# Attention in a four-layer kernel: how GpSimd and TensorE share the row sums of the softmax

## The chip, the cores and the metric

The kernel runs on one core of one Trainium2 chip. The metric is the time of one execution on the device, in microseconds (us). The engines are called PE (TensorE), DVE (VectorE), ACT (ScalarE), POOL (GpSimd) and SP (SyncE, which here only issues transfers).

## The reference

Four layers follow each other on a tensor x of 4 x 128 x 64 x 64 (batch, channels, height, width): attention, a binarised convolution, a state-space layer and a linear attention. The change lies in the first one, which is, in short:

```
xn   = group_norm(x, 8 groups)
q, k, v = split(qkv_w @ xn + qkv_b)          # 4 heads of 32 channels, 4096 positions
attn = softmax(q^T k / sqrt(C))              # 4096 x 4096 for each batch and head
out  = proj_w @ (attn @ v) + proj_b + xn
```

## The kernel before

The attention takes 4 batches one after the other, in each 4 heads, in each 8 chunks of 512 query positions: 128 chunks. In a chunk the 4096 keys are 32 tiles of 128, taken as 16 pairs. Keys lie on the partitions, queries along the columns.

For each pair PE computes two tiles of scores (`pair_scores`, L570) into PSUM, and ACT takes the exponential of both at once, 128x1024 (L508), into one of the eight buffers of `probs`. PE then multiplies the tiles with v in eleven slots (`slot`, L574): each of the first ten slots takes three tiles in three strips of 32 columns (L584), and with a fourth strip, a single column of ones (L585), sums one of its three tiles over the keys. The last slot takes tiles 30 and 31, and its ones column takes `prob_sums`, a tile in which POOL has added up all the other tiles of the chunk (L371). So the denominators of the softmax are ten tiles summed on PE and 22 tiles added on POOL. `SUMMED` lists POOL's tiles (L201): those with e % 3 != 2, and tiles 30 and 31. POOL makes 21 adds of 128x512 a chunk, each of which waits for the one before it.

The order on every engine is written out by hand. `slot_at` says behind which pair a slot stands on PE: slots 0 to 8 in the same chunk, slot 9 behind the start of the next chunk, slot 10 behind pair 2 of the next chunk (`slot_late`). PE runs its queue strictly in that order, and between the scores it issues blocks of scores for the next chunk's row maxima (L548), which go through a ring of three PSUM banks and are reduced by DVE (L399). Slot 10 waits for POOL's sum (`sum_done`, L579). Behind slot 10, ACT copies the accumulated rows out of PSUM (L491), between its third and fourth exponential. Behind pair 10 ACT also makes three copies (L486) for the next head's q and k.

ACT may overwrite a buffer of `probs` when PE's slot and POOL's add that read it are done; `slot_of` (L282) and `last_of` (L281) give their numbers. `prob_sums` has two buffers, by the parity of the chunk.

Of the kernel before, what the change touches and what calls it, by code (L numbers as in the profile page):

```python
# [8 lines left out]
ALU = mybir.AluOpType  # L9
# [6 lines left out]
CH = 512  # L16
# [49 lines left out]
ET = HW // 128  # L66
PAIRS = ET // 2
# [130 lines left out]

SLOTS = 11
NP = 8  # L200
SUMMED = [e for e in range(ET) if e % 3 != 2 or e >= 3 * (SLOTS - 1)]  # L201
ADDS = len(SUMMED) - 1
BANKS = 3


# [47 lines left out]
def attention(nc, X, t):  # L253

    with ExitStack() as ctx:
        sem = lambda n: ctx.enter_context(nc.semaphore(n))
        sb = lambda n, s, dt=F32: ctx.enter_context(nc.sbuf_tensor(n, s, dt))
# [3 lines left out]
        KS = [sb(f"k_stack{i}", [128, HW], F16) for i in range(2)]  # L261
        VS, VN = sb("v_tiles", [128, HEADS, ET, HD]), sb("v_next", [128, ET, HD])
        P = sb("probs", [128, NP, 2, CH])
        PA = sb("prob_sums", [128, 2, CH])
        AO = sb("att_out", [128, HW])
        OS, RS = sb("out_sums", [128, CH]), sb("recip_rows", [HD, CH])
        M8 = sb("block_max", [128, DT, CPB])
# [2 lines left out]
        S, A, O = pst("scores", [128, 4, CH]), pst("ring", [128, BANKS, CH]), pst("out_acc", [128, CH])  # L270
# [4 lines left out]
        b_mm, exp_done, pv_done, sum_done, o_copied = sem("b_mm"), sem("exp_done"), sem("pv_done"), sem("sum_done"), sem("o_copied")  # L275
# [2 lines left out]
        LAST = CPB - 1  # L278
        cols = lambda c: bass.ds(c * CH, CH)
        rows = lambda h: slice(HD * h, HD * h + HD)  # L280
        last_of = lambda p: max(i for i, e in enumerate(SUMMED) if e // 2 <= p)  # L281
        slot_of = lambda p: (2 * p + 1) // 3  # L282
        slot_at = {3: (0,), 4: (1,), 6: (2,), 7: (3,), 9: (4,), 10: (5,), 12: (6,), 14: (7,), 15: (8,)}
        slot_late = {0: (9,), 2: (10,)}
# [52 lines left out]
        def batches(eng, batch, tallies):  # L337
            with counted_loop(eng, B - 1, *tallies) as b:
                batch(b, True)
            batch(B - 1, False)  # L340

        def heads(eng, chunk, tallies):

            for h in range(HEADS):
                chunk(h, 0, 0, (h - 1, LAST) if h > 0 else None)
                with counted_loop(eng, (LAST - 1) // 2, *[(x, 2 * k) for x, k in tallies(h)]) as turn:
                    chunk(h, turn * 2 + 1, 1, (h, turn * 2))
                    chunk(h, turn * 2 + 2, 0, (h, turn * 2 + 1))
                chunk(h, LAST, 1, (h, LAST - 1))
# [3 lines left out]
        @block.gpsimd  # L353
        def _(pool):
            for i, (what, v) in enumerate(((KS[0][96:128, :], MROW), (KS[1][96:128, :], MROW))):
                nc.gpsimd.memset(what, v).then_inc(ready, 1)
                pool.wait_ge(ready, i + 1)
            pool.wait_ge(primed, 1)
            ex, pv, sm = Tally(2), Tally(SLOTS), Tally(ADDS)

            def batch(b, more):
                def chunk(h, c, q, before):
                    for i, e in enumerate(SUMMED[1:]):
                        if i == 0:
                            pool.wait_ge(pv_done, pv.value())
                        if i == 0 or e // 2 != SUMMED[i] // 2:
                            pool.wait_ge(exp_done, ex.value(e // 2 + 1))
                        if i > 0:
                            pool.wait_ge(sum_done, sm.value())
                        src = lambda k: P[:, (k // 2) % NP, k % 2, :]  # L370
                        nc.gpsimd.tensor_tensor(PA[:, q, :], src(0) if i == 0 else PA[:, q, :], src(e), ALU.add).then_inc(sum_done, 1)  # L371
                        sm.n += 1
                    ex.n += PAIRS
                    pv.n += SLOTS

                heads(pool, chunk, lambda h: [(ex, PAIRS), (pv, SLOTS), (sm, ADDS)])

            batches(pool, batch, [(ex, PAIRS * CHUNKS), (pv, SLOTS * CHUNKS), (sm, ADDS * CHUNKS)])

        @block.vector  # L380
        def _(dve):

            for s, k in ((ring_free[0], 1), (ring_free[1], 1), (ring_free[2], 1), (exp_done, 2), (pv_done, 2 * SLOTS), (sum_done, ADDS), (o_copied, 1), (primed, 1)):
                nc.vector.memset(M4[:, 0:1], 0.0).then_inc(s, k)
# [89 lines left out]
        def _(act):  # L474
            act.wait_ge(ready, 2)
            act.wait_ge(primed, 1)
            bm, pv, sm, lns, rc = Tally(), Tally(2 * SLOTS), Tally(ADDS), Tally(), RingCount()
            nc.scalar.preload_act_table_set("natural_log_exp_and_others")
# [20 lines left out]
            def batch(b, more):  # L499
                def chunk(h, c, q, before):  # L500
                    lay = lay_of(h, c, more)
                    for j in range(PAIRS):
                        if j % 2 == 0:
                            p = (j + 1) % NP + (NP if j < NP else 0)
                            act.wait_ge(pv_done, pv.value(slot_of(p) + 1 - (SLOTS if j < NP else 0)))
                            act.wait_ge(sum_done, sm.value(last_of(p) - (ADDS if j < NP else 0)))
                        act.wait_ge(b_mm, bm.next())
# [23 lines left out]
        def _(pe):  # L531
# [3 lines left out]
            exf, ex, sm, oc = Tally(), Tally(2), Tally(ADDS), Tally(1)  # L535
# [38 lines left out]
            def slot(k, h, q, ago):  # L574
                first, final = k == 0, k == SLOTS - 1
                if first:
                    pe.wait_ge(o_copied, oc.value())
                if final:
                    pe.wait_ge(sum_done, sm.value(ADDS - ago * ADDS))  # L579
                e = 3 * k  # L580
                pe.wait_ge(exp_done, ex.value((e + 1 if final else e + 2) // 2 + 1 - ago * PAIRS))
                prob = lambda e: P[:, (e // 2) % NP, e % 2, :]
                for g in range(2 if final else 3):
                    nc.tensor.matmul(O[HD * g:HD * g + HD, :], VS[:, h, e + g, :], prob(e + g), start=first, stop=(k == SLOTS - 1 - g // 2))  # L584
                nc.tensor.matmul(O[96:97, :], t.ones[:, 0:1], PA[:, q, :] if final else prob(e + 2), start=first, stop=final).then_inc(pv_done, 1)  # L585

            def finish(lay, j, h, c):

# [7 lines left out]
            def batch(b, more):  # L596
                def chunk(h, c, q, before):
# [3 lines left out]
                    for k in slot_late[0] if before else ():  # L601
                        slot(k, before[0], 1 - q, 1)
# [3 lines left out]
                    for j in range(PAIRS):  # L606
# [14 lines left out]
                        for k in slot_late.get(j, ()) if before and j > 0 else ():  # L621
                            slot(k, before[0], 1 - q, 1)
                        if j == COPY and before:
                            oc.n += 1
                        for k in slot_at.get(j, ()):
                            if not before and k == 0:
                                pe.wait_ge(v_ready, vr.next())
                            slot(k, h, q, 0)
# [813 lines left out]
def program(nc, d, out):  # L1442
    with ExitStack() as ctx:
        X = ctx.enter_context(nc.sbuf_tensor("x_all", [128, N], F32))
        with ExitStack() as l0:
            sb = lambda n, s, dt=F32: l0.enter_context(nc.sbuf_tensor(n, s, dt))
            t = Kept()
            t.qk_w = sb("qk_w", [128, HEADS, 128])
            t.qk_full = sb("qk_full", [128, 256])
            t.v_w = sb("v_w", [128, 128])  # L1450
            t.proj_w = sb("proj_w", [128, 128])
            t.qk_b = sb("qk_b", [128, HEADS])
            t.ident = sb("ident", [128, 128])
            t.ident16 = sb("ident16", [128, 128], F16)
            t.sel = sb("sel", [97, 2 * HD])
            t.ones = sb("ones_sq", [128, HD])
            t.qk_scale = sb("qk_scale", [128, 4])
            t.out_b = sb("out_b", [128, 1])
            setup_attention(nc, d, X, t)
            attention(nc, X, t)  # L1460
        binary_conv(nc, d, X)
        mamba(nc, d, X)
        linear_attention(nc, d, X, out)
# [74 lines left out]
```

## Time and profile before

| what | us |
|---|---|
| median of 3 runs | 6782.48 (6773.97 to 6786.59) |
| the profiled execution | 6779.3 |
| its span, from the first to the last instruction | 6777.4 |
| PE busy over the span | 5814.1 (86%) |
| DVE busy | 5406.2 (80%) |
| POOL busy | 4800.1 (71%) |
| ACT busy | 3991.0 (59%) |

The busy times are averages over four layers that work quite differently. The attention fills about the first 4200 us. A timeline of one engine gives, for each instruction or run of equal instructions, its start, its length and, in brackets, the idle time ahead of it and what ended that. The granted clock is that of PE, as a share of 2.4 GHz; 0.50 is 1.2 GHz.

### The profile page before, as it was taken

Reading aid. Unit: us, or ns where it says so; the run is one execution under the profiler, and the core shown is the slowest. Engines: PE = TensorE matmul, PEld = TensorE weight load, DVE = VectorE, ACT = ScalarE, POOL = GpSimd, SP = SyncE. Lnnn points to the kernel's source line nnn. Section 1 sums busy time; section 2 is a strip of 40 time slices with the busy share of each in tenths; the row PEclk is TensorE's granted clock in tenths of the full one; section 3 lists DMA queues with packets and bytes.
Section 4 is the critical chain, followed back from the end, with each engine's and each line's share of the span. In section 5 each row is a group of like instructions: output and inputs, shape, how many; then the busy total and the mean of one; then the engine's idle time right before and its main releaser. Section 6 shows DMA issues by size and latency. Waiting matters only on the chain. (4 is left out here: it accounts for less than half of the span.)

```text
span 6777.4 us, 91490 instructions
## 1 busy us (share of the span) xinstructions
PE 5814.1 (86%) x24940; PEld 1859.7 (27%) x24940; DVE 5406.2 (80%) x6675; ACT 3991.0 (59%) x4755; POOL 4800.1 (71%) x3312
## 2 busy tenths in 40 slices
PE   5999998999999999999999998577878787878768
PEld 2222222222222222222222222222323232323235
DVE  7777777777777777777777775599999999999986
ACT  3666665666666666666666666355555555555533
POOL 3888877888877888877888887066666666666651
PEclk8999999999999999999999999799888888888899
DMA  1000000000000000000000000133333333333321
GB/s 54 0 1 1 0 1 1 0 1 1 0 1 1 0 1 0 0 1 0 0 1 0 0 1 7 35 127 123 125 125 124 123 122 123 125 125 124 125 79 50
DMA packets 80620, 293.21 MB, mean 43 GB/s; under 512 B 6741, under 2 KB 8704, under 8 KB 79872
## 3 DMA queue, kind: packets, MB, share of 16 engines
q1 hardware_dynamic: 78988, 289.68, 12.5%
q8 instruction: 110, 1.80, 0.1%
q14 instruction: 126, 1.03, 0.0%
q10 hardware_dynamic: 1396, 0.70, 0.0%
HBM read 279.87 MB, written 10.49 MB: 43 GB/s over the span
## 5 line engine op out<-in xcount | busy, mean ns | idle before, releaser
L371 POOL TENSOR_TENSOR prob_sums<-prob_sums,probs 128x512 f32<-128x512 f32 x2560 | 3255.9, 1272 | 627.5 <-ACT probs L508 456.6
L399 DVE TENSOR_REDUCE block_max<-ring 128x1 f32<-128x512 f32 x4096 | 2602.6, 685 | 678.6 <-PE ring L548 671.3
L508 ACT ACTIVATE probs<-scores,qk_scale 128x1024 f32<-128x1024 f32 x2048 | 2204.8, 1111 | 1319.2 <-PE scores L570 1214.1
L1177 POOL TENSOR_TENSOR l_state_c<-l_state,l_bc_rows 128x1024 f32<-128x1024 f32 x512 | 1205.9, 2355 | 843.9 <-DVE l_state L1148 843.9
L548 PE MATMUL ring<-k_stack,q_stack 96*128 96x512 f16 x4096 | 1572.0, 390 | 158.3 <-DVE k_stack L410 115.9
L584 PE MATMUL out_acc<-probs,v_tiles 128*32 128x512 f32 x8192 | 1497.1, 609 | 84.1 <-POOL prob_sums L371 78.9
L570 PE MATMUL scores<-q_stack,k_stack 98*128 (+1 forms) x4096 | 1410.7, 385 | 37.5 <-DVE xn_batch L452 9.2
L965 PE MATMUL l_y_acc<-l_state_c,l_ident 128*128 128x512 f32 x2048 | 1090.4, 669 | 298.8 <-POOL l_state_c L1177 298.3
L585 PE MATMUL out_acc<-probs,ones_sq 128*1 128x512 f32 x2560 | 1315.0, 595 | 0.0
L1148 DVE TENSOR_TENSOR_SCAN l_state<-l_decay,l_h_in 128x1024 f32<-128x1024 f32 x512 | 1169.4, 2284 | 20.4 <-ACT l_decay L1062 8.0
L1062 ACT ACTIVATE l_decay<-l_delta,l_A 128x504 f32<-128x504 f32 x1024 | 661.1, 704 | 482.4 <-DVE l_state L1148 478.7
L548 PEld LDWEIGHTS ring<-k_stack,q_stack 96*128 (+1 forms) x4096 | 397.4, 97 | 1668.3 <-issue 633.4
L965 PEld LDWEIGHTS l_y_acc<-l_state_c,l_ident 128*128 128x128 f32 x2048 | 410.5, 211 | 966.3 <-POOL l_state_c L1177 493.2
L1135 DVE TENSOR_TENSOR l_h_in<-l_bc_rows,l_delta_x 128x1024 f32<-128x1024 f32 x512 | 628.9, 1228 | 24.7 <-DVE l_delta_x L1113 6.6
L570 PEld LDWEIGHTS scores<-q_stack,k_stack 98*128 98x128 f16 x4096 | 385.1, 99 | 674.6 <-ACT probs L508 246.4
L584 PEld LDWEIGHTS out_acc<-probs,v_tiles 128*32 128x32 f32 x8192 | 212.7, 108 | 553.6 <-issue 256.8
L980 PE MATMUL l_y_acc<-l_xc,l_skip_diag 128*128 128x512 f32 x128 | 120.6, 1098 | 169.4 <-DVE l_y_gated L1118 169.4
L930 PE MATMUL l_front<-l_x_norm,l_taps 128*128 128x512 f32 x512 | 232.2, 595 | 2.2 <-DVE l_x_norm L1099 2.2
L371 POOL TENSOR_TENSOR prob_sums<-probs 128x512 f32<-128x512 f32 x128 | 162.7, 1271 | 98.1 <-ACT probs L508 97.6
L1167 POOL TENSOR_TENSOR l_log_rest<-l_one_plus,l_vec 128x1024 f32<-128x1024 f32 x32 | 60.5, 1891 | 170.4 <-ACT l_one_plus L1042 170.4
L486 ACT ACTIVATE k_stack<-ring,qk_b 32x512 f32 (+1 forms) x256 | 173.9, 679 | 3.3
L420 DVE CAST q_stack<-ring 2x512 f32 (+1 forms) x128 | 89.2, 697 | 99.1 <-PE ring L563 99.1
(219 smaller groups left out, 3871.4 us busy)
## 6 DMA issues: line engine op xcount, KB each, us to landing
l_bc_rows<-l_bc_dram SPq DMA_DIRECT2D x256, 1024.0 KB, 5.2
x_all<-in_x SPq DMA_DIRECT2D x4, 2048.0 KB, 15.0
out<-out_tile SPq DMA_DIRECT2D x32, 256.0 KB, 2.0
l_bc_dram<-l_bc_rank SPq DMA_DIRECT2D x32, 64.0 KB, 1.6
conv_wt<-in_l_wt SPq DMA_DIRECT2D x1, 576.0 KB, 4.4
conv_wr<-in_l_wr SPq DMA_DIRECT2D x1, 576.0 KB, 4.8
qk_w<-in_qk_w ACTq DMA_DIRECT2D x1, 256.0 KB
l_w_in<-in_l_w_in SPq DMA_DIRECT2D x1, 256.0 KB
```

Source lines behind the costliest of these rows:

```text
L371: nc.gpsimd.tensor_tensor(PA[:, q, :], src(0) if i == 0 else PA[:, q, :], src(e), ALU.add).then_inc(sum_done, 1)
L399: nc.vector.reduce_max(M8[:, n % DT, n // DT:n // DT + 1], bank, AX.X).then_inc(free, 1)
L508: nc.scalar.activation(P[:, j % NP, :, :], S[:, 2 * (j % 2):2 * (j % 2) + 2, :], ACT.Exp, scale=t.qk_scale[:, 1:2]).then_inc(exp_done, 1)
L548: m = nc.tensor.matmul(bank, QS[nh % 2][0:96, bass.ds(nc_ * CH + (n % DT) * 128, 128)], KS[nh % 2][0:96, (n // DT) * CH:(n // DT + 1) * CH ...
L570: m = nc.tensor.matmul(S[:, 2 * (j % 2) + i, :], KS[h % 2][0:98, e * 128:(e + 1) * 128], QS[h % 2][0:98, cols(c)], start=True, stop=True)
L584: nc.tensor.matmul(O[HD * g:HD * g + HD, :], VS[:, h, e + g, :], prob(e + g), start=first, stop=(k == SLOTS - 1 - g // 2))
L585: nc.tensor.matmul(O[96:97, :], t.ones[:, 0:1], PA[:, q, :] if final else prob(e + 2), start=first, stop=final).then_inc(pv_done, 1)
L965: m = nc.tensor.matmul(PY[:, v % DH, :], ident[:], HC[:, v % RING, k, :], start=False, stop=(v // DH == GR - 1 and k == SG - 1))
L1062: e = nc.scalar.activation(by_token(DA[:, v % RING, k, :])[:, :, 1:], by_token(DEL[:, v % DH, :])[:, :, 1:], ACT.Exp, scale=Am[:, n:n + 1])
L1135: nc.vector.tensor_tensor(HB[:], rows, DTX[:, h, :].unsqueeze(1).to_broadcast([128, SG, CH]), ALU.mult).then_inc(hb_done, 1)
L1148: nc.vector.tensor_tensor_scan(flat(HS[:, v % RING]), flat(DA[:, v % RING]), flat(HB[:]), 0.0, ALU.mult, ALU.add).then_inc(scanned, 1)
L1177: nc.gpsimd.tensor_tensor(HC[:, v % RING], HS[:, v % RING], rows, ALU.mult).then_inc(hc_done, 1)
```

## The change

POOL no longer adds single tiles but whole pairs, 128x1024, into a `prob_sums` of double width, and in the end folds the two halves into one, 128x512. PE's ones columns take both tiles of five pairs (1, 4, 7, 10 and 13) in the first ten slots, still one tile for each slot; POOL takes the other eleven pairs with ten wide adds. `last_of` follows the new order of the adds, and the last slot's ones column reads the folded half.

```diff
-SUMMED = [e for e in range(ET) if e % 3 != 2 or e >= 3 * (SLOTS - 1)]
-ADDS = len(SUMMED) - 1
+BY_PE = [1, 4, 7, 10, 13]
+ONES_AT = [2 * p + i for p in BY_PE for i in range(2)]
+POOLED = [p for p in range(PAIRS) if p not in BY_PE]
+ADDS = len(POOLED)
...
-        PA = sb("prob_sums", [128, 2, CH])
+        PA = sb("prob_sums", [128, 2, 2, CH])
...
-        last_of = lambda p: max(i for i, e in enumerate(SUMMED) if e // 2 <= p)
+        last_of = lambda p: max(1, max(i for i, x in enumerate(POOLED) if x <= p))
...
-                    for i, e in enumerate(SUMMED[1:]):
+                    for i, p in enumerate(POOLED[1:]):
                         if i == 0:
                             pool.wait_ge(pv_done, pv.value())
-                        if i == 0 or e // 2 != SUMMED[i] // 2:
-                            pool.wait_ge(exp_done, ex.value(e // 2 + 1))
+                        pool.wait_ge(exp_done, ex.value(p + 1))
                         if i > 0:
                             pool.wait_ge(sum_done, sm.value())
-                        src = lambda k: P[:, (k // 2) % NP, k % 2, :]
-                        nc.gpsimd.tensor_tensor(PA[:, q, :], src(0) if i == 0 else PA[:, q, :], src(e), ALU.add).then_inc(sum_done, 1)
+                        nc.gpsimd.tensor_tensor(PA[:, q], P[:, 0] if i == 0 else PA[:, q], P[:, p % NP], ALU.add).then_inc(sum_done, 1)
                         sm.n += 1
+                    pool.wait_ge(sum_done, sm.value())
+                    nc.gpsimd.tensor_tensor(PA[:, q, 0, :], PA[:, q, 0, :], PA[:, q, 1, :], ALU.add).then_inc(sum_done, 1)
+                    sm.n += 1
...
-                nc.tensor.matmul(O[96:97, :], t.ones[:, 0:1], PA[:, q, :] if final else prob(e + 2), start=first, stop=final).then_inc(pv_done, 1)
+                nc.tensor.matmul(O[96:97, :], t.ones[:, 0:1], PA[:, q, 0, :] if final else prob(ONES_AT[k]), start=first, stop=final).then_inc(pv_done, 1)
```

## Rows read from the trace of the kernel before

**Rows 1.** The page's 40 slices of the span: PE busy in tenths, granted clock.

```profile
PE   5999998999999999999999998577878787878768
...
PEclk8999999999999999999999999799888888888899
```

**Rows 2.** POOL's timeline: start, us, engine, line, operation, count [idle before].

```profile
607.17 5.38 POOL L371 TENSOR_TENSOR prob_sums<-prob_sums,probs 128x512 f32<-128x512 f32 x4 [0.41 <-ACT probs L508]
...
2267.54 1.27 POOL L371 TENSOR_TENSOR prob_sums<-probs 128x512 f32<-128x512 f32 x1
...
2278.89 9.35 POOL L371 TENSOR_TENSOR prob_sums<-prob_sums,probs 128x512 f32<-128x512 f32 x7 [1.14 <-ACT probs L508]
2289.11 9.37 POOL L371 TENSOR_TENSOR prob_sums<-prob_sums,probs 128x512 f32<-128x512 f32 x7 [0.87 <-ACT probs L508]
2298.44 1.27 POOL L371 TENSOR_TENSOR prob_sums<-probs 128x512 f32<-128x512 f32 x1
...
4169.81 27.77 POOL L371 TENSOR_TENSOR prob_sums<-prob_sums,probs 128x512 f32<-128x512 f32 x20
```

**Rows 3.** ACT's timeline, in the same stretches.

```profile
605.90 2.35 ACT L508 ACTIVATE probs<-scores,qk_scale 128x1024 f32<-128x1024 f32 x2 [1.90 <-PE scores L570]
...
2284.72 1.11 ACT L508 ACTIVATE probs<-scores,qk_scale 128x1024 f32<-128x1024 f32 x1 [2.02 <-PE scores L570]
...
2287.81 2.12 ACT L508 ACTIVATE probs<-scores,qk_scale 128x1024 f32<-128x1024 f32 x2
2290.46 3.36 ACT L508 ACTIVATE probs<-scores,qk_scale 128x1024 f32<-128x1024 f32 x3 [0.54 <-PE scores L570]
```

**Rows 4.** PE's timeline: slot 10, the scores of pair 10, and longer waits.

```profile
602.24 0.39 PE L548 MATMUL ring<-k_stack,q_stack 96*128 96x512 f16 x1 [2.29 <-DVE k_stack L410]
...
613.62 0.62 PE L584 MATMUL out_acc<-probs,v_tiles 128*32 128x512 f32 x2
...
2267.63 0.62 PE L584 MATMUL out_acc<-probs,v_tiles 128*32 128x512 f32 x2 [0.42 <-POOL prob_sums L371]
...
2284.30 0.38 PE L570 MATMUL scores<-q_stack,k_stack 98*128 x1
...
2298.54 0.62 PE L584 MATMUL out_acc<-probs,v_tiles 128*32 128x512 f32 x2 [0.54 <-POOL prob_sums L371]
...
3985.64 0.63 PE L584 MATMUL out_acc<-probs,v_tiles 128*32 128x512 f32 x2 [2.36 <-POOL prob_sums L371]
...
4168.50 0.62 PE L584 MATMUL out_acc<-probs,v_tiles 128*32 128x512 f32 x2 [1.31 <-POOL prob_sums L371]
```

**Rows 5.** Waits from 140 to 4215 us: total us, times, longest us.

```profile
PE out_acc L584 <- POOL prob_sums L371: 78.9, 114, 8.8
```

**Rows 6.** POOL's groups by form: count | busy us, mean ns | idle before.

```profile
L371 POOL TENSOR_TENSOR prob_sums<-prob_sums,probs 128x512 f32<-128x512 f32 x2560 | 3255.9, 1272 | 627.5 <-ACT probs L508 456.6 <-POOL prob_sums L371 0.4
L1177 POOL TENSOR_TENSOR l_state_c<-l_state,l_bc_rows 128x1024 f32<-128x1024 f32 x512 | 1205.9, 2355 | 843.9 <-DVE l_state L1148 843.9
...
L1167 POOL TENSOR_TENSOR l_log_rest<-l_one_plus,l_vec 128x1024 f32<-128x1024 f32 x32 | 60.5, 1891 | 170.4 <-ACT l_one_plus L1042 170.4
...
L1413 POOL TENSOR_TENSOR kv_map<-v_ln_w,kv_mask 128x128 f32<-128x128 f32 x1 | 0.5, 459 | 6.5 <-DMA o_w<-in_l_o 6.5
```

**Rows 7.** The page's costliest groups, of DVE: in the attention, in a later layer.

```profile
L399 DVE TENSOR_REDUCE block_max<-ring 128x1 f32<-128x512 f32 x4096 | 2602.6, 685 | 678.6 <-PE ring L548 671.3
...
L1148 DVE TENSOR_TENSOR_SCAN l_state<-l_decay,l_h_in 128x1024 f32<-128x1024 f32 x512 | 1169.4, 2284 | 20.4 <-ACT l_decay L1062 8.0
```

**Rows 8.** 7 us behind a wait of PE: length, PE busy (count), granted clock, DMA.

```profile
351.41:358.41 7.00, 7.00 (x25) 0.55 0.01 2
602.24:609.24 7.00, 7.00 (x35) 0.76 0.00 0
...
1122.95:1129.95 7.00, 6.79 (x47) 1.00 0.01 2
...
4168.50:4175.50 7.00, 6.83 (x40) 1.00 0.01 2
```

## The prediction, made before the change was run

> **What bounds the kernel now.** I read the page's forty slices first: over the attention (the first 24 or so slices) PE is busy in nine tenths and its granted clock is nearly full [rows 1]. That says PE, but not what sets the length of one chunk. For that I took GpSimd's own timeline over one chunk of a head [rows 2]. A chunk repeats every 30.90 us (2267.54 to 2298.44). The reader should look at the brackets: GpSimd waits for an exponential 0.87 us before 2289.11, and then runs seven adds without a pause, 9.37 us, until 2298.48. These are the seven tiles still to be summed from pair 11 on: tile 22, tiles 24 and 25, 27, 28, 30 and 31. So GpSimd has caught up with ScalarE at pair 11 and falls behind after it: ScalarE has the last exponential (pair 15) done at 2293.8 [rows 3], and the sum is ready 4.7 us later.
>
> The next thing is who waits for that sum. In PE's timeline slot 10, which multiplies the sum by the ones column, starts at 2298.54, right behind the last add, after 0.54 us in which PE did nothing; a chunk earlier it was 0.42 us [rows 4]. The table of waits has 114 such waits at L584 for L371, 78.9 us in all [rows 5]; the attention has 4 x 4 x 8 = 128 chunks. PE takes its queue in order, so the scores of pairs 3 and up stand behind slot 10. This closes a ring that sets the period: slot 10 at 2267.63, PE's queue up to the scores of pair 10 (2284.30 to 2284.68) [rows 4], ScalarE's exponential of pair 10, its three copies for the next head, then the exponential of pair 11 from 2287.81 [rows 3], GpSimd from 2289.11, the sum at 2298.48, slot 10 of the next chunk. Nothing in the ring idles but for hand-overs, so what is added to GpSimd's last stretch is added to every chunk.
>
> **The change, part by part.**
>
> *GpSimd's number of elements* stays: 21 adds of 512 become ten of 1024 and one of 512. The busy time falls a little: a 128x512 add takes 1272 ns, a 128x1024 operation with two full operands 2355 ns in a later layer [rows 6], so 21 x 1.272 = 26.7 us become 10 x 2.355 + 1.272 = 24.8 us. The size fits one line: from 459 ns at 128 columns and 1272 at 512 the slope is 2.117 ns a column, which gives 2356 at 1024. This saving lies where GpSimd waits for exponentials anyway, so I cost it at nothing.
>
> *GpSimd's last stretch* is what counts. From pair 11 on, before: seven adds, 9.37 us, that is 7 x 1.272 and six hand-overs of 0.078. After: pairs 11, 12, 14 and 15 whole, then the fold, as only pair 13 is PE's: 4 x 2.355 + 1.272 + 4 x 0.078 = 11.00 us. That is eight tiles and a fold in place of seven tiles: **+1.63 us**. GpSimd is still caught up at pair 11: before it, from 2278.89 on, come pairs 6, 8 and 9 whole, and as pair 9's exponential is done before pair 10's starts at 2284.72 [rows 2, 3], the third of them ends by 2287.2, 1.9 us ahead of 2289.11. The bounds for the wide add, which the attention does not show, are 1891 ns (one operand a broadcast vector [rows 6]) and twice 1272 = 2544 ns; they give 9.15 and 11.76 us, -0.22 and +2.39. I take 2355, the same operand kinds and the line through the 512-column adds.
>
> The Trainium skill (GPSIMD Engine Reference, section 3.1) times a GpSimd add of 2048 columns at 4497 ns. Half of that, 2249 ns, is an estimate for the wide add from that page; it would make the last stretch 10.58 us and my forecast some 46 us lower. The rows at 1024 columns are 5% above it, and I go by them.
>
> *PE's clock* comes on top. PE's wait ahead of slot 10 grows from about 0.54 to about 2.17 us, in each chunk. The trace has waits of that length: at the end of a head PE waits 2.29 us for k_stack (before 602.24), in all 15 times 2.29 to 2.37 us, and once 2.36 us ahead of slot 10 itself (at 3985.64) [rows 4]. I asked for the granted clock in the 7 us behind each of these 16 [rows 8]. It stays at 1.00 behind two of them. Behind ten it is 0.76 or 0.77, behind four 0.55; since the clock has only its two levels of 2.4 and 1.2 GHz, 0.76 means 0.24 x 7 / 0.5 = 3.4 us at half speed and 0.55 means 6.3 us. Half of that time is lost for a PE that is never idle: 1.68 or 3.15 us, over all 16 a mean of 1.84 us. A wait of 1.31 us (slot 10 at 4168.50) was followed by a full clock [rows 4, 8]. On a line from nothing at 1.31 to 1.84 at 2.30, a wait of 2.17 us costs 1.60 us. I take **1.5 us**, a little under the line, since its lower end is a single wait. The half clock would fall on the stretch from slot 10 to the scores of pair 10, on the ring, so nothing covers it. The bounds are nothing and 3.15.
>
> *Chunks without the wait.* 14 of 128 chunks end with no wait for the sum, mostly at the end of a head, where PE comes later for its own reasons. At 613.62 slot 10 starts 1.07 us behind the last add (612.55), and ScalarE has pair 14 done at 608.25 [rows 2 to 4]. After: pairs 14 and 15 and the fold, 2 x 2.355 + 1.272 + 2 x 0.078 = 6.14 us, begun at about 608.35 and done at 614.5; slot 10 about 1.0 us later. That wait is too short for the clock by the row of 1.31.
>
> *Last chunk.* There the PE has nothing else to do and GpSimd runs through: 27.77 us for 20 adds behind the first [rows 2], some 29.2 us in all; after, 10 x 2.355 + 1.272 + 0.78 = 25.6, so -3.6 us. Three other batch ends pay 1.63 each, together 4.9.
>
> *At nothing:* PE's ones columns read another tile of the same slot, one per slot as before; the buffers of pairs go back to ScalarE at sums that are done long before it asks (pair 13's buffer is asked for behind pair 3 of the next chunk, its last sum is pair 12's). If this cover failed, ScalarE's next exponential would wait for one wide add, 2.4 us. The first add of a chunk needs pair 2's exponential; that is done before the fold ends, as GpSimd's end moves out.
>
> **The sum.** 114 waits less the four at the ends of the batches leave 110 chunks: 110 x (1.63 + 1.50) = 344; 14 x 1.0 = 14; ends 4.9 - 3.6 = 1. Together +359 us on the profiled execution's 6779.3 (span 6777.4 and 1.9 around it): **7138 us**. The median of the runs, 6782.5, is 0.05% above that execution, so the two can be compared.
>
> **Rivals.**
> - *The clock holds.* Two of the 16 waits cost no clock, and 2.17 is shorter than 2.29. Then 110 x 1.63 + 15 = 194: 6973 us. Against it: 14 of 16.
> - *The clock stays low for 6.3 us each time*, as behind four of the waits: 110 x 4.78 + 15 = 541, 7320 us. Against it: ten of the 14 dips were of 3.4 us.
> - *The other side: the wide add is cheaper here.* The 2355 ns rows stand beside a scan of DVE that reads two tiles; in the attention most of DVE's time goes into a reduction of one tile [rows 6, 7]. If the wide add took less than (9.37 - 1.272 - 0.312) / 4 = 1.947 us, the last stretch would be shorter than before; at 1891 ns it gives 110 x -0.22 = -24 us, 6755 us, and no dip of the clock. Against it: the line through 128 and 512 columns, the latter taken within the attention, ends at 2356. The Trainium skill (GPSIMD Engine Reference, section 1) says that GpSimd shares its SBUF interfaces with VectorE and that the two contend when a DVE instruction has two SBUF inputs; by that rule the later layers' rows would be dear ones. The equal slope in the attention speaks against it here.
> - *No change:* the wide add close to 1.95 us, the point from which the sign turns. Nothing in the rows lies there.
>
> **How the numbers follow.** Forecast (longer chain and a dipping clock in most chunks) 0.63, its own range 7083 to 7176 (1.0 to 1.84 us of clock per chunk). Clock holds 0.18; clock dips in some chunks only, between the two, 0.06; low for longer in most chunks, or an add near its upper bound (110 x (2.39 + 1.5) + 15 = 443, 7222 us), 0.05. Cheaper add 0.05, no change 0.03. A measurement of this kernel tells about 0.2% from no change. So faster 0.05, same 0.03, slower 0.92. The range reaches down to the case in which the clock holds and a little above the forecast's own: 6968 to 7190, with 0.13 left out below and above.
>
> **What would show it.** After: L371's wide form at about 2355 ns; a last stretch of four wide adds and a fold, 11.0 us; PE's wait at L584 for the sum of about 2.2 us in some 110 chunks; a granted clock in the attention lower by about 0.05 (3.4 us at half speed in 34), with the dips right behind slot 10; a period of 34.0 us within a head, 32.5 if the clock holds. The prediction is wrong if the wide add is under 1.95 us, or if GpSimd is not caught up at pair 11, or if PE's clock stays full.

## The result, and the profile after

The changed kernel takes 7024.25 us (median of 4 runs, 7002.97 to 7027.86) against 6779.11 us for the kernel before: a ratio of 1.0357, 95% interval 1.0343 to 1.037. It is slower, by 245 us where 359 were forecast. The profiled execution is the quickest of the four, 7002.97 us with a span of 7001.2.

The page of the changed kernel, busy PE and granted clock in 40 slices:

```profile
PE   5888888899888889898899889567877878787778
...
PEclk8999999999999999999999999789988888898889
```

Against [rows 1] PE falls from nine tenths to eight in many slices. The two groups of the changed GpSimd, by form (count | busy us, mean ns | idle before):

```profile
L371 POOL TENSOR_TENSOR prob_sums<-prob_sums,probs 128x1024 f32<-128x1024 f32 x1152 | 2723.9, 2364 | 1055.8 <-ACT probs L511 1003.5
...
L374 POOL TENSOR_TENSOR prob_sums<-prob_sums 128x512 f32<-128x512 f32 x128 | 161.7, 1263 | 10.0
```

A wide add takes 2364 ns, as the 2355 of [rows 6] let expect. GpSimd is less busy than before (4568.9 us over the span against 4800.1) and waits more. Its timeline over one chunk of a head, the counterpart of [rows 2]:

```profile
2582.50 2.36 POOL L371 TENSOR_TENSOR prob_sums<-probs 128x1024 f32<-128x1024 f32 x1
2585.97 2.36 POOL L371 TENSOR_TENSOR prob_sums<-prob_sums,probs 128x1024 f32<-128x1024 f32 x1 [1.11 <-ACT probs L511]
2591.45 4.81 POOL L371 TENSOR_TENSOR prob_sums<-prob_sums,probs 128x1024 f32<-128x1024 f32 x2 [3.11 <-ACT probs L511]
2596.85 4.80 POOL L371 TENSOR_TENSOR prob_sums<-prob_sums,probs 128x1024 f32<-128x1024 f32 x2 [0.60 <-ACT probs L511]
2604.08 9.68 POOL L371 TENSOR_TENSOR prob_sums<-prob_sums,probs 128x1024 f32<-128x1024 f32 x4 [2.43 <-ACT probs L511]
2613.84 1.26 POOL L374 TENSOR_TENSOR prob_sums<-prob_sums 128x512 f32<-128x512 f32 x1
2615.06 2.36 POOL L371 TENSOR_TENSOR prob_sums<-probs 128x1024 f32<-128x1024 f32 x1
```

The last stretch is there as reckoned: GpSimd waits 2.43 us for pair 11, then makes four wide adds and the fold, from 2604.08 to 2615.10, 11.02 us in place of 9.37. The period is 32.56 us (2582.50 to 2615.06) in place of 30.90. But PE's side of it is not as reckoned. The waits of PE between 140 and 4440 us (total us, times, longest), the counterpart of [rows 5]:

```profile
PE out_acc L587 <- POOL prob_sums L374: 185.9, 126, 8.0
...
PE ring L566 <- DVE max_cols L421: 72.1, 106, 0.8
```

The wait for the sum is there in 126 chunks now, but the second line is new: PE waits for DVE's `max_cols`, which turns the row maxima into the two columns that PE needs for the next chunk. In PE's timeline of the same chunk:

```profile
2609.28 0.33 PE L566 MATMUL ring<-ident,max_cols 128*2 128x128 f16 x3 [0.64 <-DVE max_cols L421]
...
2615.16 0.62 PE L587 MATMUL out_acc<-probs,v_tiles 128*32 128x512 f32 x2 [1.37 <-POOL prob_sums L374]
```

PE's idle time is 0.64 us at the row maxima and 1.37 us ahead of slot 10, two pieces in place of the one of 2.17 us that was predicted. What holds DVE is seen when its rows stand beside the one wide add that runs at that time. DVE of the changed kernel:

```profile
2607.07 0.19 DVE L417 TENSOR_REDUCE row_max<-block_max 128x4 f32<-128x32 f32 x1
2607.29 1.62 DVE L419 TENSOR_SCALAR max_cols<-row_max 128x4 f16<-128x4 f32 x1
2608.95 0.17 DVE L421 SCALAR_TENSOR_TENSOR max_cols<-row_max,max_cols 128x4 f16<-128x4 f32 x1
```

GpSimd's second add of the last stretch, alone:

```profile
2606.52 2.37 POOL L371 TENSOR_TENSOR prob_sums<-prob_sums,probs 128x1024 f32<-128x1024 f32 x1
```

An operation on four columns takes 1.62 us and ends at 2608.91, 0.02 us after the add (2608.89). Over all chunks it lasts (min/median/max in ns) in the kernel before

```profile
L416 DVE TENSOR_SCALAR max_cols<-row_max x128: 172/846/1206, 109.1 to 4161.6; 128x4 f16<-128x4 f32 x128
```

and in the changed kernel

```profile
L419 DVE TENSOR_SCALAR max_cols<-row_max x128: 171/1652/2334, 110.0 to 4380.4; 128x4 f16<-128x4 f32 x128
```

The longest is in each case just under one add of GpSimd, 1272 and 2364 ns. In the changed kernel 117 of the 128 operations start while an add of GpSimd runs, and every one of them ends 0.03 to 0.05 us behind the end of that add; the other 11 take 0.17 us. In the kernel before, 123 start beside an add and end 0.03 to 0.06 us behind it, and the other five take 0.17 us.

Last, the clock behind slot 10's wait (length, PE busy, granted clock, DMA; 8 us each, four chunks of the changed kernel):

```profile
2582.60:2590.60 8.00, 8.00 (x41) 1.00 0.01 2
2615.16:2623.16 8.00, 8.00 (x41) 1.00 0.00 0
2680.29:2688.29 8.00, 8.00 (x35) 0.79 0.00 0
2779.55:2787.55 8.00, 8.00 (x35) 0.79 0.00 0
```

Of 122 waits under 3 us, 23 were followed by a dip, a stretch at the lower clock. A mean of 0.79 over 8 us is 3.4 us at half speed, a loss of 0.21 x 8 = 1.7 us; all 23 together lose some 40 us. But the kernel before loses 9 us behind its own such waits, and over the whole attention, from 140 us to the end of the last add (4197.6 and 4419.4 us), the clock records lose 61 us before and 89 us after. So of the 222 us by which the attention is longer in the profiled execution, 110 x 1.66 = 183 us are the longer last stretch and 28 the clock; 11 are left for the ends of heads and batches. The other three runs are some 20 us longer at a granted clock of 0.934 to 0.936 instead of 0.938, which points to more dips.

### The profile page after: what moved, and what is told of

Its sections match the earlier page's. It is cut to its first block and busy times, and to the rows that moved or that the text cites. A ratio compares the mean times of both kernels' runs of the same rounds, so it can differ in the third digit from the quotient of the medians.

```text
span 7001.2 us, 88242 instructions
## 1 busy us (share of the span) xinstructions
PE 5861.9 (84%) x24940; PEld 1863.1 (27%) x24940; DVE 5487.6 (78%) x6675; ACT 3992.8 (57%) x4755; POOL 4568.9 (65%) x2032
## 5 line engine op out<-in xcount | busy, mean ns | idle before, releaser
L371 POOL TENSOR_TENSOR prob_sums<-prob_sums,probs 128x1024 f32<-128x1024 f32 x1152 | 2723.9, 2364 | 1055.8 <-ACT probs L511 1003.5
L587 PE MATMUL out_acc<-probs,v_tiles 128*32 128x512 f32 x8192 | 1514.9, 613 | 191.4 <-POOL prob_sums L374 185.9
L371 POOL TENSOR_TENSOR prob_sums<-probs 128x1024 f32<-128x1024 f32 x128 | 301.4, 2355 | 113.4 <-ACT probs L511 109.2
L494 ACT COPY out_sums<-out_acc 97x512 f32<-97x512 f32 x128 | 75.1, 586 | 233.6 <-PE out_acc L588 233.4
L419 DVE TENSOR_SCALAR max_cols<-row_max 128x4 f16<-128x4 f32 x128 | 193.0, 1508 | 4.4
```

The costliest lines, as they stand in the source:

```text
L371: nc.gpsimd.tensor_tensor(PA[:, q], P[:, 0] if i == 0 else PA[:, q], P[:, p % NP], ALU.add).then_inc(sum_done, 1)
```

## The experiments

Theory A: what counts is the ring from slot 10 through PE, ScalarE and GpSimd's stretch behind pair 11 back to slot 10; PE's idle time in that ring costs clock on top, once it is long enough in one piece. Theory B: wide adds cost by themselves, by holding up DVE or the memory. All ratios are to the kernel before, run beside it on the same chip.

**e1: wide adds early, single tiles late.** In short, with PE's ones columns on the tiles that are left:

```
WIDE = [0, 2, 3, 5, 6, 8, 9]
NARROW = [21, 22, 24, 25, 27, 28, 30, 31]
...
  for p in WIDE[1:]:  PA[:, q] += pair p            # 128x1024
  PA[:, q, 0, :] += PA[:, q, 1, :]                  # the fold
  for e in NARROW:    PA[:, q, 0, :] += tile e      # 128x512
```

> Pairs up to 9 stay wide, the fold comes right behind them, and from pair 10 on GpSimd adds single tiles as in the kernel before (PE's ones columns take tiles 20, 23, 26 and 29 there). Theory A, the last stretch behind pair 11 sets the period: it is seven narrow adds again, 9.4 us, perhaps begun 0.3 us late because of the fold, so a period within a head of 30.9 to 31.2 us, 6780 to 6825 us in all, and max_cols on DVE back at about 0.8 us. Theory B, wide adds cost by themselves, by holding DVE or the memory up wherever they stand: six of ten are left, so more than half of the loss, above 6900 us.

6829.0 us, 1.0083 (1.0066 to 1.0099). GpSimd's timeline from the fold on:

```profile
2648.38 1.27 POOL L375 TENSOR_TENSOR prob_sums<-prob_sums 128x512 f32<-128x512 f32 x1
2649.72 10.72 POOL L380 TENSOR_TENSOR prob_sums<-prob_sums,probs 128x512 f32<-128x512 f32 x8
```

The eight narrow adds follow the fold without a pause, so the fold makes the stretch start late; within a head the period is 31.25 us, 0.35 above the kernel before. Six of ten wide adds are left, and less than a quarter of the loss. That speaks for A; the total lies a little above A's range. DVE's `max_cols` takes 1.11 us in the median, not the expected 0.8.

**e2: the kernel before with one more add at the end of each chunk.**

```
+                    pool.wait_ge(sum_done, sm.value())
+                    nc.gpsimd.tensor_tensor(PX[:], PA[:, q, :], PA[:, q, :], ALU.add).then_inc(sum_done, 1)
+                    sm.n += 1
```

> The kernel before with one more 128x512 add at the end of each chunk, into a spare tile that nobody reads, on which slot 10 waits too: a last stretch of 10.7 us without any wide add. Theory A: the period grows by 1.35 us in some 114 chunks, 154 us; PE's wait ahead of slot 10 is 0.54 + 1.35 = 1.9 us, as max_cols on DVE stays at 0.8 us and takes none of it; by the prediction's line a wait of 1.9 us costs about 1.1 us of clock, 125 us, so about 7055 us, and 6935 if the clock holds. Theory B: no wide add, no loss, 6780 us.

6991.3 us, 1.0328 (1.0311 to 1.0345). Not one wide add, and most of the loss of the changed kernel. The expectation missed one size, the group shows it:

```profile
L375 POOL TENSOR_TENSOR prob_spare<-prob_sums 128x512 f32<-128x512 f32 x128 | 132.8, 1037 | 10.0
```

An add whose operands are the same tile takes 1037 ns and not 1272. With it the sum is 1.115 x 114 = 127 us; the waits ahead of slot 10 are 1.6 us, 50 of 118 are followed by a dip, and these lose 84 us, 75 more than in the kernel before. Together 202 without the ends of heads, measured 218.

**e3: the changed kernel with a wait of the predicted size.**

```
+                    pool.wait_ge(sum_done, sm.value())
+                    nc.gpsimd.tensor_tensor(PX[:], PA[:, q, 0, 0:CH // 2], PA[:, q, 0, CH // 2:CH], ALU.add).then_inc(sum_done, 1)
+                    sm.n += 1
```

> The changed kernel with a 128x256 add behind the fold, into a spare tile, on which slot 10 waits too: 0.73 + 0.08 us more on the last stretch, so that PE's wait ahead of slot 10 is 1.37 + 0.81 = 2.18 us, the wait that the prediction reckoned with. Theory A with the prediction's price of 1.5 us of clock for such a wait, against the 0.4 us that the changed kernel pays now: 114 x (0.81 + 1.1) = 218 us, about 7240 us. If the clock's price is the same as in the changed kernel: 114 x 0.81 = 92 us, about 7115 us.

7247.9 us, 1.0703 (1.0685 to 1.0721). An add of 0.72 us, and the kernel loses 224 us more. One of slot 10's waits in PE's timeline, and the clock of the 8 us behind four of them:

```profile
1433.05 1.07 PE L591 MATMUL out_acc<-probs,v_tiles 128*32 128x512 f32 x2 [2.07 <-POOL prob_spare L378]
```

```profile
1058.02:1066.02 8.00, 8.00 (x32) 0.62 0.00 0
1095.51:1103.51 8.00, 8.00 (x32) 0.61 0.00 0
1433.05:1441.05 8.00, 8.00 (x35) 0.80 0.00 0
1467.91:1475.91 8.00, 8.00 (x41) 1.00 0.00 0
```

In this profile 121 waits of 2.17 us on average lose 180 us, 1.49 us each, by the same count. The prediction's price for a wait of 2.17 us, 1.5 us, was right; the changed kernel just does not have that wait.

**e7: the changed kernel with DVE's operation freed from GpSimd.** The four columns are scaled one by one, and the second part takes the first as a scalar for each row, over a reduction that widens it:

```
-                nc.vector.tensor_scalar(MC[:, :, 0], M4[:], -1.0 / MROW, None, ALU.mult).then_inc(m_step, 1)
+                for k in range(DT):
+                    m = nc.vector.tensor_scalar(MC[:, k, 0:1], M4[:, k:k + 1], -1.0 / MROW, None, ALU.mult)
+                m.then_inc(m_step, 1)
                 dve.wait_ge(m_step, ms.next())
-                nc.vector.scalar_tensor_tensor(MC[:, :, 1], M4[:], -1.0 / MROW, MC[:, :, 0], ALU.mult, ALU.subtract).then_inc(m_cols, 1)
+                nc.vector.reduce_max(D4[:], MC[:, :, 0:1], AX.X).then_inc(m_step, 1)
+                dve.wait_ge(m_step, ms.next())
+                for k in range(DT):
+                    m = nc.vector.tensor_scalar(MC[:, k, 1:2], M4[:, k:k + 1], -1.0 / MROW, D4[:, k:k + 1], ALU.mult, ALU.subtract)
+                m.then_inc(m_cols, 1)
```

> The changed kernel with the two small DVE operations of the row maxima written column by column, in forms that should not wait for GpSimd; the same values. Theory A: max_cols takes 1.6 us because it is held until GpSimd's wide add ends. Freed, DVE hands over about 0.6 us earlier, PE comes to slot 10 that much earlier and waits 2.0 us in one piece in place of 1.37, with a dip of the clock in most chunks: the sum comes no earlier, and the time rises by about 114 x 1.0 us, to 7130 us. Rival, the 0.6 us on DVE are part of the loss: the time falls by up to 114 x 0.64 = 73 us, to 6950. Second rival, the length of max_cols has nothing to do with GpSimd: no wait goes away, 7024 us.

7120.2 us, 1.0511 (1.0494 to 1.0527): 96 us slower than the changed kernel because DVE is faster. DVE's timeline in one chunk:

```profile
2641.66 0.34 DVE L421 TENSOR_SCALAR max_cols<-row_max 128x1 f16<-128x1 f32 x4
2642.03 0.16 DVE L424 TENSOR_REDUCE max_high<-max_cols 128x4 f32<-128x4 f16 x1
2642.22 0.58 DVE L427 TENSOR_SCALAR max_cols<-row_max,max_high 128x1 f16<-128x1 f32 x4
```

GpSimd runs three wide adds from 2638.65 to 2645.89 there, and DVE passes through beside them in 1.14 us with nine operations, where two took 1.83 us. Over the whole attention none of the 512 operations of the first part takes over 158 ns, though 446 of them start beside an add:

```profile
L421 DVE TENSOR_SCALAR max_cols<-row_max x512: 145/147/158, 110.2 to 4496.9; 128x1 f16<-128x1 f32 x171
```

PE's wait for `max_cols` is gone from its table, and its waits for the sum are

```profile
PE out_acc L594 <- POOL prob_sums L375: 258.6, 124, 7.9
```

The 120 waits under 3 us are 2.0 us on average; 88 of them are followed by a dip, and these lose 162 us. This is the kernel that the prediction had reckoned with: +346 us against +359 forecast.

**e8: only the choice of tiles.** The tile lists of the changed kernel, one tile at a time, no fold:

```
-SUMMED = [e for e in range(ET) if e % 3 != 2 or e >= 3 * (SLOTS - 1)]
+BY_PE = [1, 4, 7, 10, 13]
+ONES_AT = [2 * p + i for p in BY_PE for i in range(2)]
+SUMMED = [e for e in range(ET) if e not in ONES_AT]
...
-    ... prob(e + 2), start=first, stop=final)
+    ... prob(ONES_AT[k]), start=first, stop=final)
```

> Only the choice of tiles is changed: PE's ones columns take the pairs 1, 4, 7, 10 and 13, GpSimd adds the other 22 tiles one by one as before, with no fold. The last stretch has eight narrow adds, 10.7 us. Theory A: 1.35 us more in each chunk, a wait of 1.9 us ahead of slot 10 with max_cols back at 0.8 us, and about 1.0 us of clock: 6775 + 114 x 2.35, about 7040 us. Rival, which tiles PE takes costs nothing and the loss is that of the wide form: 6775 us.

7058.5 us, 1.0419 (1.0403 to 1.0435). The last stretch in GpSimd's timeline:

```profile
2639.92 10.70 POOL L373 TENSOR_TENSOR prob_sums<-prob_sums,probs 128x512 f32<-128x512 f32 x8 [1.92 <-ACT probs L510]
```

Eight adds, 10.70 us, as expected. Which tiles PE takes is no free choice: with the same number of tiles on each engine, one tile moved behind pair 11 costs 284 us. By the counts, 1.34 x 114 = 153 are the add, and the clock loses 143 (behind 82 of 119 waits of 1.8 us) where the kernel before loses 9, together 287. So of the +1.65 us in the changed kernel's last stretch the choice of tiles gives +1.33 and the fold +1.34, and the wide form takes back about 1.0.

**e4: the changed kernel with slot 10 one pair later.** The same edit makes e5 from the kernel before and e6 from e1:

```
-        slot_at = {3: (0,), 4: (1,), 6: (2,), 7: (3,), ...}
-        slot_late = {0: (9,), 2: (10,)}
+        slot_at = {4: (0,), 5: (1,), 6: (2,), 7: (3,), ...}
+        slot_late = {0: (9,), 3: (10,)}
-        COPY, FIN, ... = 2, 4, ...
+        COPY, FIN, ... = 3, 4, ...
```

> The changed kernel with slot 10 behind pair 3 of the next chunk in place of pair 2, slots 0 and 1 one pair later, and ScalarE's copy of the sums behind its fourth exponential. Theory A: the ring from slot 10 to the sum is about 1.0 us shorter, the wait ahead of slot 10 falls to about 0.4 us, no dip of the clock; period 31.5 us within a head, about 6850 us. Theory B: the wide adds are as dear as before, above 6990 us.

6831.4 us, 1.0086 (1.0069 to 1.0103): 193 us of the loss are gone with all wide adds in place. B falls in its plain form. GpSimd's fold, and PE's timeline at the end of that chunk:

```profile
2677.42 1.26 POOL L374 TENSOR_TENSOR prob_sums<-prob_sums 128x512 f32<-128x512 f32 x1
```

```profile
2672.86 0.38 PE L566 MATMUL ring<-ident,max_cols 128*2 128x128 f16 x4 [0.72 <-DVE max_cols L421]
...
2678.92 1.02 PE L588 MATMUL out_acc<-prob_sums,ones_sq 128*1 128x512 f32 x2
```

Slot 10 begins 0.24 us after the fold's end (2678.68), without a wait: PE itself is late now. And DVE's hold, which cost nothing as long as PE had to wait for the sum anyway, now lies on the path.

**e9: e4 with e7's row maxima**, to see how much of the rest is that hold.

> The changed kernel with both: slot 10 behind pair 3, and the row maxima in the column form that does not wait for GpSimd. In e4 PE waited about 0.7 us for max_cols in each chunk, and slot 10 started 0.2 to 0.3 us behind the end of the fold. Theory A: without the wait for max_cols PE comes to slot 10 0.7 us earlier, but the sum is only 0.2 us away, so the ring through GpSimd takes over at 31.2 us: 114 x 0.2 = 25 us less than e4, about 6805 us, with a short wait of 0.5 us ahead of slot 10 again. Rival, the hold of DVE is what is left of the loss in e4: the whole 0.7 us come back, about 6745 us.

6803.1 us, 1.0041 (1.0027 to 1.0054), 28 us less than e4 where 25 were expected. In PE's waits

```profile
PE out_acc L594 <- POOL prob_sums L375: 62.8, 105, 7.9
```

the sum is back: about 0.4 us a time once the ends of batches are left out, where 0.5 was expected. Taking the hold away gave 0.25 of 0.7 us, then the ring came next.

**e5: the kernel before with the late slot 10.**

> The kernel before with slot 10 behind pair 3 of the next chunk in place of pair 2, slots 0 and 1 one pair later, and ScalarE's copy of the sums behind its fourth exponential. If the ring through GpSimd's last stretch sets the period also in the kernel before (theory A), its 0.54 us wait goes away and PE alone is left: 114 x 0.54 = 62 us less, about 6715 us. If the kernel before is bound by PE and that wait is only where PE idles (rival): no change, 6775 us.

6735.7 us, 0.9944 (0.993 to 0.9957), faster than both kernels. The ring bounds the kernel before too, but its removal gave 0.30 us a chunk (a period of 30.60 us), not the whole 0.54.

**e6: e1 with the late slot 10.**

> Wide adds up to pair 9, fold, single tiles from pair 10 on, and slot 10 behind pair 3 as well. Theory A: the ring of e1 (31.25 us) is shortened by 1.0 us, under PE's own 30.4: about 6715 us, the same as the kernel before with the late slot; wide adds gain nothing even there, as GpSimd's busy time bounds nothing. Rival, fewer and wider adds help once the wait is gone: below 6700 us.

6776.5 us, 1.0004 (0.9995 to 1.0013). Both expectations missed: it is 41 us slower than e5. No wait for the sum is left within a head, and the period is 30.9 us. PE's timeline has what e5 has not:

```profile
2632.47 0.38 PE L572 MATMUL ring<-ident,max_cols 128*2 128x128 f16 x4 [0.25 <-DVE max_cols L427]
```

But such waits are 49 in the attention and 10 us in all, so they are a part of the 41 us only; what the rest is stays open. DVE's operation is later in e6 because the add that runs when it starts ends later: the operation lasts 1.12 us in the median against 0.85 in e5, and in both kernels it ends with the add.

## Why the prediction came out as it did

**What bounds the kernel: right.** The ring through slot 10 and GpSimd's last stretch was read from the trace before, and e4, e5 and e8 show it from three sides.

**The last stretch: right.** 11.02 us measured, 11.00 predicted; a wide add of 2364 ns, 2355 taken from a later layer. The 2249 ns that were worked out from the Trainium skill (GPSIMD Engine Reference, section 3.1) are 5% under it. The period without a dip is 32.56 us, 32.5 predicted. The rival of a cheaper add in the attention is out. That GpSimd's saved busy time gains nothing agrees with the variants: e6, which keeps wide adds and has no wait for the sum within a head, and e9, which has 0.4 us of it left, do not come under e5.

**The step that failed: "PE's wait ahead of slot 10 grows from about 0.54 to about 2.17 us, in each chunk".** It was 1.37. The prediction added the whole delay to that one wait and did not ask who else GpSimd's longer operation holds up. DVE's `max_cols` was held 0.8 us longer (846 to 1652 ns in the median), PE spent 0.64 us of its spare time waiting for it six microseconds earlier, and 1.37 us were left for slot 10. Together that is 2.01 us; the last 0.16 us are missing in e7 too, where the wait is 2.0 us in one piece, and their cause stays open. The 846 ns for four columns beside 190 ns for the reduction ahead of it could be read in the trace before. The Trainium skill (SBUF — State Buffer, section on who interferes with whom) says that a `tensor_scalar` on DVE can use a second port pair, which is GpSimd's as well, and that of a DVE and a GpSimd operation which both need it the one that starts first has it for its whole length while the other is blocked. By that rule `max_cols` cannot end before the add beside which it starts, and the trace agrees: 0.02 us behind it in the rows above. The prediction named that contention, from the other side only: as something that might slow GpSimd.

**What followed from it.** The clock term, 110 x 1.50 = 165 us, was mis-sized: behind slot 10 the clock lost 40 us in the profile, over the attention 28 us more than before, and some 20 us more than that in the other runs. The granted clock of the attention fell by 0.006 (0.985 to 0.979) where 0.05 was expected. The prediction's price for a wait of 2.17 us was right (1.49 in e3), as was the reading that dips would fall right behind slot 10. The measured time lies between the rival "the clock holds" (6973) and the forecast (7138); it is the case "the clock dips in some chunks only", which had been given 0.06. It lies in the stated range of 6968 to 7190 because that range reached down to the rival; the forecast's own, 7083 to 7176, missed it. So that the number came out within the range is in part luck.

**The ends.** In the last chunk GpSimd does not run through as was reckoned. It waits 1.87 and 2.83 us for exponentials, and 30.6 us pass from the end of the chunk before (4388.84) to the last add's (4419.42), in place of 25.6. The 3.6 us that the prediction took off there were not gained. What the ends of heads cost was not measured apart.

## What to carry to other kernels

An accumulator that is finished at a fixed place in another engine's queue is bounded by what remains behind its last input, not by its total: count the work behind the last arrival, keep the large pieces and the fold out of it, and place the consumer's wait as late as the queue allows. Before giving an idle engine a longer instruction, look for short instructions of a neighbour that already last too long; here such a one grew with it. And an engine's idle time is not all alike: here two waits of 0.64 and 1.37 us cost less than one of 2.0.

## What the runs showed of the hardware

PE's clock fell behind waits well under those that the kernel before had shown. For slot 10's waits, counted over the 8 us behind each: none of 37 waits of 1.0 to 1.3 us in the changed kernel, 5 of 41 of 1.3 to 1.42 us, 16 of 36 of 1.42 to 1.6 us; of the waits of 1.6 to 2.0 us 37 of 79 in e2, and of 2.0 to 2.5 us 72 of 87 in e7. The mean loss for a wait is 0.32 us in the changed kernel (1.35 us a wait), 0.71 in e2 (1.56), 1.20 in e8 (1.78), 1.35 in e7 (1.98) and 1.49 in e3 (2.17). A straight line from 1.31 us on, as in the prediction, is under it in the middle.

A DVE operation with one operand of four columns lasted up to 2334 ns where it started beside an add of GpSimd, and 171 to 174 ns where it did not (changed kernel); written as four operations of one column it was not held at all (at most 158 ns each, 0.34 us for the four, e7).
